# Two heads in one strip of 32 rows: fewer column-picking products and fewer state products in a linear-attention phase

**Profile.** One profiled execution on the slowest core, in us unless ns is written; L12 is line 12 of the kernel. 1 busy time (PEld: TensorE's weight loads), 2 busy tenths in 40 slices (PEclk: granted clock), 3 DMA queues, 4 the chain that ended last, 5 costly groups with the idle time before them and its releaser, 6 DMA issues. The chain is left out here.

```text
span 2437.6 us, 50785 instructions
## 1 busy us (share of the span) xinstructions
PE 2119.4 (87%) x17009; PEld 1095.5 (45%) x17009; DVE 1776.3 (73%) x3150; ACT 1501.6 (62%) x3219; POOL 1162.6 (48%) x1240
## 2 busy tenths in 40 slices
PE   6999996889999999999999999927898988989648
PEld 3777762344444444444444444413444444444233
DVE  6777653787878788777788787648887887887273
ACT  5666642666666667666667666603776776777521
POOL 4444423655567655567655576032454444444320
PEclk9999995999999999999999999956999999999868
DMA  2000000000000000000000000002221212121163
GB/s 78 2 2 2 2 1 15 1 1 0 0 0 0 0 0 0 0 0 0 0 0 0 0 0 1 1 26 57 58 60 48 60 49 59 54 62 37 40 223 87
DMA packets 67562, 62.50 MB, mean 26 GB/s; under 512 B 9089, under 2 KB 58882, under 8 KB 67362
## 3 DMA queue, kind: packets, MB, share of 16 engines
q1 hardware_dynamic: 67362, 59.95, 8.3%
HBM read 42.36 MB, written 17.56 MB: 25 GB/s over the span
## 5 line engine op out<-in xcount | busy, mean ns | idle before, releaser
L756 ACT ACTIVATE b_probT<-banks 128x512 f32<-128x512 f32 x512 | 305.8, 598 | 320.0 <-PE banks L845 319.6
L1638 DVE TENSOR_REDUCE c_nmax<-banks 128x2 f32<-128x1024 f32 (+3 forms) x512 | 403.9, 818 | 123.0 <-PE banks L1515 118.4
L709 POOL TENSOR_TENSOR b_vprod<-b_xvg,b_wv 128x2560 f32<-128x2560 f32 x62 | 277.7, 4479 | 450.1 <-DVE b_wv L964 447.6
L935 DVE TENSOR_REDUCE b_nmax<-banks 128x2 f32<-128x1024 f32 x256 | 312.5, 1221 | 192.9 <-PE banks L835 187.5
L745 ACT ACTIVATE b_prob<-banks,b_nmax 128x512 f32<-128x512 f32 x512 | 352.1, 688 | 20.0 <-DVE b_nmax L935 18.5
L1360 POOL TENSOR_SCALAR_AFFINE_SELECT c_ex<-c_ex 128x256 f32<-128x256 f32 x512 | 201.9, 406 | 331.8 <-ACT c_ex L1428 221.3
L845 PEld LDWEIGHTS banks<-ident,b_prob 128*128 128x128 f32 x2048 | 228.2, 141 | 261.1 <-issue 185.1
L1428 ACT ACTIVATE c_ex<-banks 128x512 f32<-128x512 f32 x512 | 277.4, 595 | 86.6 <-PE banks L1530 83.7
L845 PE MATMUL banks<-ident,b_prob 128*128 128x128 f32 x2048 | 312.0, 279 | 7.3 <-ACT b_prob L745 1.3
L856 PE MATMUL banks<-b_probT,b_v 128*64 128x512 f32 x1024 | 275.5, 616 | 29.3 <-issue 19.8
L835 PE MATMUL banks<-b_k,b_q 64*128 64x512 f32 x1024 | 292.1, 648 | 2.9 <-ACT b_prob L745 2.2
(11 more groups left out here) (255 smaller groups left out, 3764.3 us busy)
## 6 DMA issues: line engine op xcount, KB each, us to landing
d_w<-in_L_ffn_w SPq DMA_DIRECT2D x16, 1024.0 KB, 14.7
c_stack<-c_parts SPq DMA_DIRECT2D x192, 64.0 KB, 2.0
c_k<-c_stack SPq DMA_DIRECT2D x128, 96.0 KB
c_q<-c_stack SPq DMA_DIRECT2D x64, 96.0 KB
x<-in_L_attn_x SPq DMA_DIRECT2D x16, 256.0 KB, 2.8
out<-x SPq DMA_DIRECT2D x16, 256.0 KB, 3.2
c_q<-c_shifts SPq DMA_DIRECT2D x64, 12.0 KB
c_shifts<-c_cparts SPq DMA_DIRECT2D x32, 24.0 KB
```

Source lines behind the costliest of these rows:

```text
L709: own.only(nc.gpsimd.tensor_tensor(vprod[:, :, :, :], xvg[:, i, 0:VC].rearrange("p (a e k) -> p a e k", a=1, e=E).to_broadcast([P, H, E, DH]),
L756: nc.scalar.activation(probT[:, hh, i, :], PS[:, TURN + hh, :], ACT.Copy).then_inc(turned_taken, 1)
L935: nc.vector.tensor_reduce(nmax[:, pr % 2, i, :], PS[:, 2 * (i % 2):2 * (i % 2) + 2, :], AX.X, ALU.max, negate=True).then_inc(max_ready, 1)
L1638: last = nc.vector.tensor_reduce(nmax[:, hf, t, hh:hh + 2], PS[:, buf:buf + 2, c0:c0 + (t + 1) * P], AX.X, ALU.max, negate=True)
```

**Timings so far.**

| | before |
|---|---|
| median of 3 executions | 2440.92 us (2440.54 to 2442.03) |
| profiled execution: its own time | 2439.34 us |
| profiled execution: its span | 2437.6 us |
| TensorE busy, share of the span | 87% |
| DVE / ACT / POOL busy, share of the span | 73% / 62% / 48% |
| `sums` with `sel` (L429), first phase, 512 products' passes | 62.6 us busy |
| `values` (L388), first phase, 2048 passes | 69.2 us busy |
| `state` (L416), first phase, 192 passes | 27.0 us busy |

**Reference program.**

```python
qkv = x @ Wqkv + bqkv
q, k, v = jnp.split(qkv, 3, axis=2)
kerq = _kernel(q, gamma_q, beta_q)      # square(gamma * normalised + beta)
kerk = _kernel(k, gamma_k, beta_k)
...
kv = jnp.cumsum(jnp.einsum('bhtf,bhtg->bhtfg', kerk, vh), axis=2)
out = jnp.einsum('bhtf,bhtfg->bhtg', kerq, kv)
Z = 1.0 / (jnp.einsum('bhtf,bhtf->bht', kerq, jnp.cumsum(kerk, axis=2)) + 1e-06)
out = out * Z[..., None]
...
return out @ Wo + bo
```

**Change tried.** The results of heads h and h+8 share a strip: the copy of v for the second eight heads is stored 9 columns further to the right within its window of 32, and the two `values` products add into the same rows and columns of the bank. The bank is then 128 x 256, so `oT` is half as wide; `sums` picks columns with two products per tile, each streaming 72 columns instead of 36. `values` keeps its 16 products per tile. `state` makes three products, one per tile, and DVE adds them to prefixes after its mask. In the set-up, the column of ones is written by 12 small memsets in place of one.

```diff
-        v = sb("v", [P, 3, T, H, VW])
+        v = sb("v", [P, 3, T, 2 * VB])          # VB = H // 2 * VW + G
-        oT = sb("oT", [P, T, S])
+        oT = sb("oT", [P, T, 2 * P])
+        def v_heads(b, i):
+            return v[:, b % 3, i, :].rearrange("p (g n) -> p g n", g=2)[:, :, 0:VB - G].rearrange(
+                "p g (e w) -> p g e w", w=VW)
...
-                nc.scalar.activation(oT[:, i, :], PS[:, AVB, :], ACT.Copy).then_inc(oT_ready, 1)
+                nc.scalar.activation(oT[:, i, :], PS[:, AVB, 0:2 * P], ACT.Copy).then_inc(oT_ready, 1)
...
-                for g in range(NG):
-                    for a in range(GH):
-                        last = nc.tensor.matmul(PS[a * VW:(a + 1) * VW, AVB, g * P:(g + 1) * P], v[:, b % 3, i, g * GH + a, :],
-                                                sm[:, at % 2, g, a, :], start=True, stop=True, skip_group_check=True)
+                for half_of in range(2):
+                    for e in range(2):
+                        for a in range(GH):
+                            c0 = e * (VB - G) + (half_of * GH + a) * VW
+                            last = nc.tensor.matmul(PS[a * VW:(a + 1) * VW, AVB, half_of * P:(half_of + 1) * P],
+                                                    v[:, b % 3, i, c0:c0 + VW], sm[:, at % 2, 2 * e + half_of, a, :],
+                                                    start=(e == 0), stop=(e == 1), skip_group_check=True)
...
-                    for c in range(T - 1):
-                        for i in range(c + 1):
-                            last = nc.tensor.matmul(bank[:, c * H * G:(c + 1) * H * G], kerk[:, i, :], v[:, b % 3, i, :, 0:G],
-                                                    start=(i == 0), stop=(i == c), skip_group_check=True)
+                    for i in range(T - 1):
+                        last = nc.tensor.matmul(bank[:, i * H * G:(i + 1) * H * G], kerk[:, i, :], v_heads(b, i)[:, :, :, 0:G],
+                                                start=True, stop=True)
...
-                        taken(pe, "state", b)
+                        pe.wait_ge(state_ready, b + 1)
...
-                        for g in range(NG):
-                            last = nc.tensor.matmul(bank[:, c0 + g * GH * G:c0 + (g + 1) * GH * G], oT[:, i, g * P:(g + 1) * P],
-                                                    sel[:, :, :].rearrange("p a n -> p (a n)"), start=(i == 0), stop=True,
-                                                    skip_group_check=True)
+                        heads = bank[:, c0:c0 + H * G].rearrange("p (e n) -> p e n", e=2)
+                        for half_of in range(2):
+                            last = nc.tensor.matmul(heads[:, :, half_of * GH * G:(half_of + 1) * GH * G],
+                                                    oT[:, i, half_of * P:(half_of + 1) * P],
+                                                    sel[:, :, :, :].rearrange("p e a n -> p e (a n)"), start=(i == 0),
+                                                    stop=True, skip_group_check=True)
...
+                taken(dve, "state", b)
+                own.only(nc.vector.tensor_tensor(state[:, 1, :], state[:, 0, :], state[:, 1, :], ALU.add))
+                nc.vector.tensor_tensor(state[:, 2, :], state[:, 1, :], state[:, 2, :], ALU.add).then_inc(state_ready, 1)
```

More of the change, by code:

```diff
@@ L80, in phase_linear_attention @@
     VW = 32
+    VB = H // 2 * VW + G
     PAIR = 256
@@ L94, in phase_linear_attention @@
         wo, bo_bc = sb("wo", [P, C]), sb("bo_bc", [P, C])
-        tri, sel = sb("tri", [P, P]), sb("sel", [P, GH, G])
+        tri, sel = sb("tri", [P, P]), sb("sel", [P, 2, GH, G])
         own_head, own_mask, place = sb("own_head", [P, H, G]), sb("own_mask", [P, H, G]), sb("place", [P, GH])
@@ L125, in phase_linear_attention @@
                                                              sem("scores_copied"), sem("pool_masked"))
-        in_av, oT_ready = sem("in_av"), sem("oT_ready")
+        in_av, oT_ready, state_ready = sem("in_av"), sem("oT_ready"), sem("state_ready")
         biased = sem("biased")
@@ L186, in _ @@
             own.ran(nc.gpsimd.memset(ident[:, :], 0.0))
-            own.ran(nc.gpsimd.memset(sel[:, :, :], 0.0))
+            own.ran(nc.gpsimd.memset(sel[:, :, :, :], 0.0))
             own.ran(nc.gpsimd.memset(own_head[:, :, :], 1.0))
@@ L194, in _ @@
                                             pattern=[[1, P]], channel_multiplier=-1))
-            own.ran(nc.gpsimd.affine_select(out=sel[:, :, :], in_=sel[:, :, :], compare_op=ALU.not_equal, fill=1.0,
-                                            base=0, pattern=[[-VW, GH], [-1, G]], channel_multiplier=1))
+            for e in range(2):
+                own.ran(nc.gpsimd.affine_select(out=sel[:, e], in_=sel[:, e], compare_op=ALU.not_equal, fill=1.0,
+                                                base=-G * e, pattern=[[-VW, GH], [-1, G]], channel_multiplier=1))
             own.only(nc.gpsimd.affine_select(out=own_mask[:, :, :], in_=own_head[:, :, :], compare_op=ALU.is_ge,
@@ L280, in take_qkv @@
                 if b == 0 and i == 0:
-                    act.wait_ge(v_cleared, 2)
+                    act.wait_ge(v_cleared, 1)
                 bank = bank_of(name, b)
                 nc.scalar.activation(qk[:, b % 2, i, :, :].rearrange("p a n -> p (a n)"), bank[:, 0:2 * C], ACT.Copy)
-                is_taken(nc.scalar.activation(v[:, b % 3, i, :, 0:D], bank[:, 2 * C:3 * C].rearrange("p (h g) -> p h g", h=H),
+                is_taken(nc.scalar.activation(v_heads(b, i)[:, :, :, 0:D],
+                                              bank[:, 2 * C:3 * C].rearrange("p (a e g) -> p a e g", a=2, g=D),
                                               ACT.Copy), name, b)
@@ L524, in add_output @@
                                                  X[:, b, :, :], ALU.add), "out", b)
-            own.only(nc.vector.memset(v[:, :, :, :, :], 0.0))
-            nc.vector.memset(v[:, :, :, :, D:G], 1.0).then_inc(v_cleared, 2)
+            own.only(nc.vector.memset(v[:, :, :, :], 0.0))
+            for b in range(3):
+                for i in range(T):
+                    last = nc.vector.memset(v_heads(b, i)[:, :, :, D:G], 1.0)
+            last.then_inc(v_cleared, 1)
             token_stats(0)
```

**Forecast.** TensorE was taken to bound the first phase. Savings of 29 us in picking products and 12 us in states, 41 us gross, less 3 to 8 us of waits, gave about 35 us net: 2406 us, range 2397 to 2418 us.

**After the run.** Change in run time: -1.6%.

| | before | changed |
|---|---|---|
| median | 2440.85 us (2440.5 to 2444.25, 6 runs) | 2402.72 us (2400.3 to 2407.2, 6 runs) |
| ratio, 95% interval | | 0.9843 (0.983 to 0.9855) |
| span of the profiled execution | 2437.6 us | 2399.9 us |
| first products of the second phase start at | 376.77 us | 338.67 us |
| from there to the end | 2060.8 us | 2061.2 us |

A forecast was written before the change was run, and what follows sets the result against it.

The forecast's parts named there:

- TensorE bounds the phase, other engines have room: First phase: TensorE busy 97.71 of 100 us sets the pace; DVE, ACT and POOL have a third or more free.
- A picking pass is held by its weights, so half the passes cost half: Products with sel: four passes of 72 columns for eight of 36 save 0.45 us per tile, 29 us over 64 tiles.
- Six state passes fewer save 0.76 us per batch: State products: six passes instead of twelve save 0.76 us per batch, 12 us over 16 batches.
- The two products that add into one strip might have to wait for each other: Way to a slower kernel: values loses half its overlap, 1.08 us more per tile, 69 us, ending at 2469 us; slower 0.04.
- The two adds cost 0.5 us ahead of the fourth mask: DVE's adds, estimated at 0.5 us per batch, fall ahead of the fourth mask, where DVE stands idle for 0.89 us.
- TensorE will wait for DVE and for ACT's spreads, 3 to 8 us in all: TensorE waits on DVE's and ACT's chains together for 0.2 to 0.5 us per batch, 3 to 8 us.
- the 0.74 us that were in hand: Before the change, ACT's last two spreads end at 261.36, 0.74 us ahead of the scores at 262.10.
- ACT gains back through the narrower copy of oT: On ACT's list, narrower copies of oT were to win back some time; no size given.
- 41 us gross, 35 net: Whole kernel: 29 us from picking products and 12 us from states, 41 us gross; net gain about 35 us.

**Why the prediction was right.**

The main cause of the 38.1 us: TensorE sets the pace of the phase, and the change takes passes with 128 weight columns, which cost 0.11 to 0.13 us each, out of its list. Shown by parts: with only the three state products and DVE's adds put into the old kernel it took 2428.98 us against 2440.9 us, and each batch's step went from 20.92 to 20.16 us; with only the shared strips it took 2411.63 us and the step 19.41 us. The two savings, 0.76 and 1.51 us, add up to the 2.28 us by which the step of the full change is shorter. The medians would add up to 41 us, but the four executions of each partial kernel lie 6 to 7 us apart; in the profiles the second phase starts 10.6 and 26.3 us earlier with the two parts, together 36.9 of the 38.1 us.

*TensorE bounds the phase, other engines have room.* Right. It is still busy 96.36 of 100 us. DVE and ACT had a little less than the third of their time that the prediction names, 31 and 32 us of 100, and it was enough: DVE's 77.74 us in 100 now stop no product.

*A picking pass is held by its weights, so half the passes cost half.* Half is right. Four passes of 72 columns take 0.45 us where eight of 36 took 0.91 us: 0.11 us a pass at either width of the stream. Streaming the same 144 columns per tile in half the passes halves the time, so the stream is not what is paid. The prediction's own ground, 0.114 us a pass with 36 columns against 0.127 with 144, would also fit a fixed price per pass. That was settled only afterwards: when each product was cut in two by its weights, eight passes of 64 weight columns took 0.40 us, so the number of passes is not what is paid either. What is left are the weight columns. Whether a pass with half of them is cheap by its shorter load or because the two halves overlap is not shown.

The Trainium skill, "TensorE: Matmul & The Clock Gate", section "LDWEIGHTS (loading the stationary operand)", says that a load takes the number of weight columns divided by 1.2, in ns. By that rule 128 columns take 107 ns and 64 columns 53 ns, as an estimate. The distances between passes agree, with 0.11 and 0.05 us per pass. The profile's own durations of a load are longer, with means of 191 and 136 ns, and loads overlap in it (four of 191 ns lie within 0.53 us); their difference of 55 ns agrees.

*Six state passes fewer save 0.76 us per batch.* Right: the part of the step with the state products, from one group of scores to the next, went from 5.06 to 4.29 us.

*The two products that add into one strip might have to wait for each other.* They do not: `values` takes 1.08 us before and after.

*The two adds cost 0.5 us ahead of the fourth mask.* Somewhat too little: 0.31 us each, and from the end of the state's mask at 253.20 to the fourth mask at 253.81 it is 0.61 us.

The Trainium skill, "VectorE: DVE Perf Modes", in its section on the TRN2 errata, gives (N + 151) / 0.96 ns for a float32 add of N columns, confirmed there at 512 and 2048 columns. For 144 columns that is 307 ns, as an estimate; the trace agrees, with means of 308 and 307 ns for the two adds in 100 us of the phase's middle.

*TensorE will wait for DVE and for ACT's spreads, 3 to 8 us in all.* The size, 3.5 us, lies at the low end of that range, but by half of the reason only, so that part is luck. DVE's lateness costs nothing: with only the state products and DVE's adds put into the old kernel no part of the step became longer. The wait is for ACT's spreads alone, the scaled copies of q that the next scores need; a weight load stands idle for 0.27 us ahead of each step's first scores. With ACT's copy of xnT (the transposed x of a later batch) moved behind the spreads, the last part of the step shrank from 4.88 to 4.65 us, the kernel took 2395.87 us, and the step lost 0.22 us, 3.5 us over 16 batches. The prediction let TensorE come 1.66 us sooner to the spreads, the saving at the state products included. But the transposes of xn, ACT's copy of them and two spreads form a chain of 4.88 us that starts with TensorE's own scores in the same part of the step; `sums` used to be long enough to hide it, at 5.52 us. It is as long with the old state products as with the new, so what they save does not shorten the time that ACT has. Only the 0.87 us by which that part itself got shorter (5.52 to 4.65 us) count against the 0.74 us that were in hand; with the 0.10 us from the spreads' end to the scores (256.90 to 257.00 us) that gives the wait, 0.23 us.

*ACT gains back through the narrower copy of oT.* Wrong. With the copy made 512 columns wide again (0.60 us in place of 0.38) the kernel took 2402.44 us against 2402.72, the same, and no part of a middle step became longer: ACT only waited less.

*41 us gross, 35 net.* The gross was right: by the steps of the middle TensorE's list became shorter by 2.50 us (20.92 to 18.42 us with the copy of xnT moved), 40 us over 16 batches. The loss was put at 6 us and came to 3.5, since nothing was lost to DVE; that leaves 36.5 us. The other 1.6 us of the 38.1 come from the steps at the phase's ends, which differ from the middle, and 0.8 of them from the clock (see the last section).

**What to carry to other kernels.**

Where products stream few columns, look at how far apart their starts lie: if products with 36 and with 144 streamed columns cost about the same (here 0.114 and 0.127 us a pass), the stream is not what is paid. Then pack results so that fewer weight columns are loaded and more columns are streamed per load. To tell a price of the weights from a fixed price per product, cut one product in two by its weights. After shortening one engine's slot, look for the chains inside that slot that were hidden under it: here a copy that nobody needed yet stood in front of one that the next slot waited for, and moving it gained 0.22 us a step.

**What the runs showed of the hardware.**

Mixing products of 64 weight columns with full ones cost time here. With the picking products cut to 64 weight columns, the state product with 128 between two groups of them takes 0.44 us from its start to that of the next group (205.53 to 205.97); between picking products of 128 weight columns it takes 0.30 us (242.47 to 242.77), 0.14 us less.

The Trainium skill, "TensorEngine Tiling (Array Packing)", section "Key Properties", says that changing the tiling mode drains TensorE, without a price. The 0.14 us above would fit that; no run here isolates the drain.

In these two profiles the end of the phase held another small gain. Windows of 4 us over its last products (the columns as in the 100 us window: TensorE, weight loads, DVE, ACT, POOL, granted clock), first of the kernel before and then of the changed one:

```profile
366.00:370.00 4.00, 2.58 (x12) 2.10 (x12) 0.39 (x2) 0.60 (x1) 0.00 (x0) 0.75 0.00 0
```

```profile
328.00:332.00 4.00, 1.77 (x13) 1.39 (x12) 1.09 (x4) 0.60 (x1) 0.00 (x0) 1.00 0.00 0
```

The last group of products of the phase (`out`, the output projection) in the kernel before, in the changed one, and in the changed one with ACT's copy of xnT moved behind the spreads:

```profile
367.92 1.95 PE L440 MATMUL banks<-a_wo,a_attT 128*128 128x128 f32 x8 [0.78 <-ACT a_attT L319]
```

```profile
330.64 1.13 PE L453 MATMUL banks<-a_wo,a_attT 128*128 128x128 f32 x8 [0.78 <-ACT a_attT L328]
```

```profile
326.46 2.05 PE L453 MATMUL banks<-a_wo,a_attT 128*128 128x128 f32 x8 [0.78 <-ACT a_attT L328]
```

Before, the granted clock fell from 2.4 to 1.2 GHz within these last products (0.75 of full as the mean of the window), and the final group took 1.95 us; in the changed kernel the full clock lasted, and the same group took 1.13 us. TensorE had idle stretches of 1.22 and 0.78 us ahead of the last two groups in both, so the 0.8 us come with where the fall of the clock lands, not with less work. It is not the change that holds the clock up either: with the copy of xnT moved, the clock was at 1.2 GHz in that group (0.50 of full from 325 us on), and it took 2.05 us. So 0.8 of the 38.1 us belong to this one profile.
